# GpSimd's order around the group norm's power, and copies of the chain levels by plain transfers

### Which function is being tuned?

```python
x_aux = _cbs(x, w_sta, b_sta)
y1 = [x_aux]
for _ in range(3):
    y1.append(0.9 * _maxpool(y1[-1]) + 0.1 * (_sumpool(y1[-1]) / 25))
...
y = concat([_cbs(concat(y1), w_cv1, b_cv1), _cbs(concat(y2), w_cv2, b_cv2)])
a = conv1x1(ddwv(ddwh(dwv(dwh(y)))))            # depthwise taps, then w_c1
x = x + _cbs(y * a, w_cvend, b_cvend)           # input was _gn(x)
x = x + attention(_gn(x), w1, w2)               # _gn: (g - mean) / sqrt(var + 1e-5), 32 groups
```

### What does the change do?

GpSimd issues only the two copies of level 0 of image `i + 2` at the end of a step (`end=1`), and its seven further rounds in the next step, behind the power (`first=1`). ScalarE's copies of levels 1 and 2 (`begin_twos`) are gone; GpSimd issues a plain transfer from the level into `twos` in all levels, and the first accumulation waits for it.

```diff
@@ -131,8 +131,7 @@
         self.first_max = counted("first_max", MIX - 1)
         self.done = counted("done", 1 + MIX * (LEVELS - 1))
         self.summed = counted("summed", 6 * LEVELS)
-        self.twos_begun = counted("twos_begun", LEVELS - 1, 1 - LEVELS)
-        self.twos_in = counted("twos_in", 16, -16)
+        self.twos_in = counted("twos_in", 16 * LEVELS, -16 * LEVELS)
         self.boxes_in = counted("boxes_in", 16 * LEVELS, -16 * LEVELS)
         self.rows_added = counted("rows_added", 48 * LEVELS, -48 * LEVELS)
         self.rows_copied = counted("rows_copied", 16 * LEVELS, -16 * LEVELS)
@@ -192,11 +191,6 @@
     def load_ahead(self, sp, i, levels):
         sp.dma_start(self.inner_ahead(), levels[i].rearrange("p (h w) -> p h w", w=W)).then_inc(self.ahead_in.sem, 16)
 
-    def begin_twos(self, act, i, level):
-
-        wait(act, self.done, i, ready(level))
-        self.nc.scalar.copy(self.twos[:, PITCH - 2:PITCH + ROWS], self.middle[:, level - 1]).then_inc(self.twos_begun.sem, 1)
-
     def waited(self, pool, sig, i, k):
         wait(pool, sig, i, k)
         pool.sem_inc(self.gate, 1)
@@ -205,18 +199,16 @@
 
         source, boxes = (self.middle[:, level - 1], self.boxes) if level else (self.ahead, self.ahead_boxes)
         twos, before = self.twos, 48 * level
-        if n == 0 and level:
-            self.waited(pool, self.done, i, ready(level))
-        elif n == 0:
-            self.waited(pool, self.ahead_in, i, 16)
+        if n == 0:
+            if level:
+                self.waited(pool, self.done, i, ready(level))
+            else:
+                self.waited(pool, self.ahead_in, i, 16)
             pool.dma_start(twos[:, PITCH - 2:PITCH + ROWS], source[:, :]).then_inc(self.twos_in.sem, 16)
         if n == 0:
             pool.dma_start(boxes[:, PITCH:PITCH + ROWS], source[:, 2:2 + ROWS]).then_inc(self.boxes_in.sem, 16)
         elif n == 1:
-            if level:
-                self.waited(pool, self.twos_begun, i, level)
-            else:
-                self.waited(pool, self.twos_in, i, 16)
+            self.waited(pool, self.twos_in, i, 16 * level + 16)
             pool.dma_start(twos[:, PITCH - 2:PITCH + ROWS - 1], source[:, 1:2 + ROWS],
                            accum_op=ALU.add).then_inc(self.rows_added.sem, 16)
         elif n == 2:
@@ -244,8 +236,8 @@
             pool.dma_start(boxes[:, PITCH:ROWS], twos[:, 2 * PITCH:PITCH + ROWS],
                            accum_op=ALU.add).then_inc(self.columns_added.sem, 16)
 
-    def add_level(self, pool, i, level):
-        for n in range(ROUNDS):
+    def add_level(self, pool, i, level, first=0, end=ROUNDS):
+        for n in range(first, end):
             self.add_round(pool, i, level, n)
 
     def box_sum_step(self, pool, i, level, step):
@@ -1172,11 +1164,13 @@
                     wait(pool, norm, i - 1, 4)
                     nc.gpsimd.tensor_tensor(rstd[:, :], spread[:, :], keep["minus_half"][:, 0:CT], ALU.pow).then_inc(rstd_done.sem, 1)
                 if chained:
+                    if attn:
+                        chain.add_level(pool, i + 1, 0, first=1)
                     chain.add_level(pool, i + 1, 1)
                     chain.add_level(pool, i + 1, 2)
                 if ahead:
                     chain.waited(pool, chain.columns_added, i + 1, 48 * LEVELS)
-                    chain.add_level(pool, i + 2, 0)
+                    chain.add_level(pool, i + 2, 0, end=1)
 
             steps(pool, step)
 
@@ -1424,8 +1418,6 @@
                         if s == 0:
                             silu_cv(c)
                         centre_tap(n)
-                        if n == 1:
-                            chain.begin_twos(act, i + 1, 1)
                         if s == STAGES - 1 and c:
                             inputs_hi(c - 1)
                 elif conv:
@@ -1470,8 +1462,6 @@
                         if t == 1 and conv:
                             centre_tap(BEFORE + 1)
                         exponent(t)
-                        if chained and t == MIX_AT + 1:
-                            chain.begin_twos(act, i + 1, 1)
                         if t == TILES - 1:
                             turned_hi(t)
                         if conv and t and BEFORE + t + 1 < KT * STAGES:
@@ -1485,8 +1475,6 @@
                     scale_mixed(TILES - 1)
                 if conv:
                     inputs_hi(KT - 1)
-                if chained:
-                    chain.begin_twos(act, i + 1, 2)
                 if conv:
                     for m in range(KT):
                         gated_hi(m)
```

### Where does the old version spend its time?

One profiled execution on the slowest core, in us unless ns is written; L12 is line 12 of the kernel. 1 busy time (PEld: TensorE's weight loads), 2 busy tenths in 40 slices (PEclk: granted clock), 3 DMA queues, 4 the chain that ended last, 5 costly groups with the idle time before them and its releaser, 6 DMA issues.

```text
span 1593.9 us, 17759 instructions
## 1 busy us (share of the span) xinstructions
PE 1245.5 (78%) x6702; PEld 1051.4 (66%) x6702; DVE 1154.4 (72%) x1220; ACT 725.0 (45%) x780; POOL 301.0 (19%) x256
## 2 busy tenths in 40 slices
PE   3669887678299839994799559973998299999887
PEld 1269886456188627873688448763887288788677
DVE  7878885997399819981998379855986397797443
ACT  1257665633264326531654155334543264475243
POOL 1758585011101110111011101110011101100000
PEclk9779997789599968996799869985999699999999
DMA  7321245446415750576046613662265315600100
GB/s 272 134 53 80 82 147 161 103 96 161 97 29 124 191 126 6 119 190 139 14 114 184 137 31 84 177 148 56 56 165 151 82 35 142 154 1 1 53 1 27
DMA packets 73310, 164.23 MB, mean 103 GB/s; under 512 B 33200, under 2 KB 35888, under 8 KB 73264
## 3 DMA queue, kind: packets, MB, share of 16 engines
q0 software_dynamic: 25200, 97.11, 27.2%
q1 hardware_dynamic: 47360, 66.20, 12.5%
q10 hardware_dynamic: 704, 0.30, 0.1%
HBM read 40.80 MB, written 25.17 MB: 41 GB/s over the span
## 4 chain that ended last, share of the span: by engine, by line
DMA 30%; PE 22%; issue 16%; DVE 11%; ACT 2%; POOL 1%; POOLq 0%; DVEq 0%; ACTq 0%
PE slot L1275 12%; DMA boxes<-twos 10%; PE ps_level L1275 8%; DMA twos<-boxes 6%; DMA ahead_boxes<-twos 6%; DVE between L1533 3%; DMA twos<-ahead 3%; DMA twos<-ahead_boxes 3%; PE slot L1291 2%; DMA twos<-middle 2%; DVE a L1533 2%; DVE middle L318 1%; DVE pt_all L1537 1%; DVE f_all L1562 1%; DVE c_minus_max L1542 1%
## 5 line engine op out<-in xcount | busy, mean ns | idle before, releaser
L1275 PE MATMUL ps_level<-v_all,pt_all 128*128 128x256 f32 x1536 | 204.8, 291 | 10.1 <-DVE pt_all L1537 4.8
L1275 PEld LDWEIGHTS ps_level<-v_all,pt_all 128*128 128x128 f32 x1536 | 194.3, 196 | 15.2 <-DVE pt_all L1537 9.6
L1275 PE MATMUL slot<-f_all,k_w_hi 128*128 128x512 f32 x128 | 52.2, 534 | 181.8 <-ACT f_all L1442 162.2
L1275 PE MATMUL slot<-f_all,q_all 128*128 128x512 f32 x768 | 189.8, 397 | 0.0
L1275 PEld LDWEIGHTS slot<-f_all,k_w_hi 128*128 128x128 f32 x128 | 32.5, 267 | 196.3 <-ACT f_all L1442 164.9
L1533 DVE SCALAR_TENSOR_TENSOR a<-between,k_columns,a 128x992 f32<-128x992 f32 (+1 forms) x128 | 157.5, 1231 | 3.3 <-ACT a L1389 1.0
L1275 PEld LDWEIGHTS slot<-f_all,q_all 128*128 128x128 f32 x768 | 140.1, 188 | 28.0
L1618 DVE TENSOR_TENSOR c_shift<-gmean,c_rstd 128x2 f32<-128x2 f32 x8 | 1.3, 160 | 201.1 <-POOL c_rstd L1173 201.1
L1439 ACT ACTIVATE a<-x,c_shift,c_rstd 128x1024 f32<-128x1024 f32 x16 | 19.8, 1238 | 189.4 <-DVE c_shift L1618 189.4
L1537 DVE TENSOR_TENSOR pt_all<-slot,pt_all 128x1024 fp32r<-128x1024 f32 x64 | 77.9, 1218 | 38.5 <-ACT pt_all L1403 38.2
L1389 ACT ACTIVATE a<-between,k_columns 128x1024 f32<-128x1024 f32 x64 | 79.3, 1239 | 33.1 <-DVE between L1533 32.1
(11 more groups left out here) (198 smaller groups left out, 3005.3 us busy)
## 6 DMA issues: line engine op xcount, KB each, us to landing
levels<-x_all SPq DMA_DIRECT2D x32, 512.0 KB, 2.6
boxes<-twos POOLq DMA_DIRECT2D x28, 543.0 KB, 4.7
boxes<-twos POOLq DMA_DIRECT2D x28, 527.0 KB, 4.6
x_all<-in_x SPq DMA_DIRECT2D x8, 1024.0 KB, 13.4
f_all<-levels SPq DMA_DIRECT2D x8, 1024.0 KB, 7.7
x<-in_x SPq DMA_DIRECT2D x8, 1024.0 KB, 6.1
out<-x SPq DMA_DIRECT2D x8, 1024.0 KB, 6.0
twos<-boxes POOLq DMA_DIRECT2D x14, 561.0 KB, 4.0
```

What stands on the lines that cost most here:

```text
L1275: last = nc.tensor.matmul(out, lhs, rhs, start=(n == 0), stop=(n == len(parts) - 1))
```

### How long did it take before?

| | |
|---|---|
| median, three runs | 1590.08 us |
| profiled execution, its own time | 1595.74 us |
| its span | 1593.9 us |
| mean granted TensorE clock | 0.885 |
| TensorE, VectorE, ScalarE, GpSimd busy | 1245.5, 1154.4, 725.0, 301.0 us |
| VectorE idle before the shift (L1618), eight times | 201.1 us, all released by GpSimd's power |
| ScalarE idle before the normalised input (L1439) | 189.4 us |
| TensorE idle before the projections (L1275) | 162.2 us, released by ScalarE L1442 |
| DMA transfers in the chain of work that ended last | 30% of the span |

### Did it help?

The kernel now needs 11.6% less time.

The kernel after takes 1406.15 us (median of four runs, 1405.62 to 1406.74) against 1589.14 us for the kernel before in the same comparison: a ratio of 0.8839, 95% interval 0.8802 to 0.8875, or 183 us less. It was forecast at 1418 us, between 1400 and 1440.

A forecast was written before the change was run, and what follows sets the result against it. GpSimd's program order, with level 0's transfers ahead of the power, was taken to bound the steady images. 1590 - 174 + 5 = 1421 us, then 1418 us for a small gain in the first stretch; range 1400 to 1440 us.

The forecast's parts named there:

- Main cause: In steady images GpSimd issues all eight level-0 rounds before the power; VectorE idles 33.35 us, TensorE 25.49 us.
- The witness for what would remain: The stage from the power at 1259.06 to that at 1392.13, without level 0 in the way, takes 133.1 us.
- what TensorE regains: Before the projections, TensorE gains about 26 us idle and 2 us clock; 28 to 30 us an image, about 174 us.
- what the plain copies cost: Copy by transfer adds 2.3 us in level 2, partly hidden; about 1 us charged in each of seven images.
- a first stretch that would gain a little too: As the gaps close, the first stretch gains a little, taking the sum from 1421 to 1418 us.
- The room at the mixture: Level 0's accumulations, started after the power, need about 36 us; the mixture comes 42 us after, some 5 us to spare.
- The prediction's way to a slower kernel: Rounds stretch, VectorE waits at the mixture and later levels; 33 us return, copies add 32 us: 1622 us; slower 0.03.

### Why was the prediction right, and which of its terms were not?

**Main cause, foretold rightly.** GpSimd computed the group norm's power only after issuing all eight rounds of the next image's level 0, each behind the landing of the one before. In six images VectorE idled some 33 us for it, 201.1 us in all, and TensorE 181.8 us before the projections. With the seven later rounds behind the power these fell to 6.6 and 5.9 us. With the order changed alone, and ScalarE's copies kept, the kernel took 1393.2 us against 1589.9 us, so the order accounts for 196.7 us, more than the 183 us of the whole change. With three rounds ahead of the power in place of one, the idle time before the shift was 49.1 us in place of 6.6 us, and the one run took 50 us longer.

**The witness for what would remain.** The prediction took the one image that had no level 0 in its way, 133.1 us from power to power, as the sign of the pace without that wait; the images before it take 166.3 to 167.7 us. It held: after the change the image steps take 134.5 to 135.7 us from the second on, and with ScalarE's copies kept, 131.6 to 134.8 us. The agreement to a microsecond is partly chance, as that image's projections still began at the lower clock, behind a gap of their own (0.65 in their first 15 us).

**The step that was mis-sized: what TensorE regains.** The prediction gave TensorE 26 us of idle time and 2 us of clock in each image and took 28 to 30 us, 174 us in all. The order alone measured 196.7 us, 32.8 us an image. The prediction's own witness had said as much: some 34 us lie between 133.1 us and the other images. The idle time before the projections was 25.5 us for the half of the normalised input that ScalarE writes and 3 us more for VectorE's, about 29 us an image, and the clock was worth more than 2 us: TensorE's busy time fell by 26.5 us after the change, 4.4 us an image, 21.5 us of it in the projections (their multiplications with `k_w_hi` went from 534 to 406 ns each). In the first 15 us of the projections the granted clock was 0.63 to 0.70 before, beginning at 0.50, its 1.2 GHz level, and it is 1.00, 2.4 GHz, after. The Trainium skill, "TensorE: Matmul & The Clock Gate", Part 1, says that the gate is at the lower rate by default and that activity releases it. By that rule the trace agrees: 0.50 behind the idle stretch, 1.00 in the projections once TensorE comes to them busy.

**The second one: what the plain copies cost.** They were charged about 1 us in each of seven images, which the sum then took as 5 us, not 7. Measured in the new order, the full change is 12.9 us slower than the order alone, and in the old order the copies alone made the kernel 10.7 us slower (ratio 1.008, interval 1.0055 to 1.0104). That the first accumulation of the last level starts 2.3 us later was right: it came 1.3 us after GpSimd's first issue with ScalarE's copy and 3.6 us with the transfer in five of six images. The error lies in what follows. The later accumulation is issued behind the store of the output and no longer ahead of it, and takes 6.1 to 6.7 us in place of 4.4 to 4.8 us; the last level takes 10.6 us longer over six images. VectorE's wait for that level went from 9.0 to 23.5 us, TensorE's for the second sum from 14.9 to 30.4 us, and TensorE was busy 9.3 us longer, part of it at the lower clock behind that wait. How the 12.9 us divide between the late start, the stretched transfers and the clock was not isolated. One image, the first, has 5.6 us of the difference: there VectorE waits 6.45 us for the level and not 1.11 us, and one of its transfers, beside two loads of SyncE's, takes 9.6 us where it takes 6.6 to 6.8 us in the two images after it. Why it takes that long there is open.

So two terms were off in opposite directions, 23 us too little gained and about 8 us too little lost. A third, 3 us for a first stretch that would gain a little too, had no source: the first power comes at 388.7 us after the change, 389.7 us with the order alone and 391.6 us with the copies behind the power as well, so the traces can't tell 3 us there. The sum of the three (23 - 8 - 3) is the 12 us by which the forecast stood above the time measured. That it fell inside the range is in part luck: with the order's gain put right alone it would have been 1395 us, below the range.

**The room at the mixture.** Level 0's sums have to be there when VectorE joins them with the maxima, some 43 us after the power. The prediction gave them 5 us to spare after their late start (its 42 us were counted from the shift; from the power it was 43.4 us), and they have that: the mixture came 43.1 us after the power, with no wait. With the two copies put behind the power as well it came no later relative to the power, while GpSimd's idle time ahead of the next level shrank from 12.7 to 9.0 us. The prediction's way to a slower kernel, 1622 us with VectorE waiting at that mixture, did not come about for this reason.

### What carries over to other kernels?

When the idle time of a busy engine ends at a tiny instruction of an otherwise idle one, look at what that one does in program order before it: here 1 us of arithmetic stood behind transfers that GpSimd only had to issue and wait for, and they made it 33 us late. An image or iteration that lacks the suspected work shows the pace that remains; here it came nearer (some 34 us an image) than the sum of terms (28 to 30 us; measured 32.8 us). Price both halves of a change apart: here the better kernel is the one with the new order and ScalarE's copies, 1393 us, since ScalarE had the time and the transfer's latency lay on the path.

### What did the runs show of the hardware?

A short gap before the projections cost three quarters of the clock that a long one cost. With gaps of 28 us and more in six images the multiplications with `k_w_hi` took 534 ns each, with gaps of 3.9 to 5.0 us there 512 ns, and with none there 406 ns; their time together with the `k_w_lo` ones was 79.7, 74.6 and 58.2 us. With ScalarE's copies kept and the new order, four images had a gap of 1.46 us there, and the mean was 413 ns. So of a long gap in TensorE's work the last few microseconds are worth more than the first, and an estimate from idle time alone comes out too low: three rounds of level 0 ahead of the power in place of one cost 27.0 us of idle time and 21.7 us of busy time.

A transfer that copies 128 x 1090 values within the on-chip memory needed 2.5 us, at most 2.84 us, from the end of GpSimd's issues to the release of the next one in the last level, where ScalarE's copy of the same values took 1.10 us. The accumulating transfers behind it in the last level stretched as well, in the image shown to 6.42 and 6.79 us against 4.6 us for most, while SyncE stored the output, loaded the next input and then loaded two stored levels. The Trainium skill, "Trainium Kernel Development and Optimization", Key Constraints, says that transfers issued from SyncE, ScalarE and GpSimd all run on the same 16 DMA engines and interleave. The trace agrees in part: the two stretched ones have such a transfer beside them, but so has the one of 4.89 us between them, and with the order alone the accumulation issued 1.3 us ahead of the store took 4.71 us. There the store was the slower one: the stores' median is 6.0 us with the order alone and 4.7 us with the full change. The chain of waits of the kernel after, in that level:

```profile
750.75 3.04 DMA twos<-middle
...
754.68 6.42 DMA twos<-middle
...
761.68 4.89 DMA boxes<-twos
...
767.13 6.79 DMA boxes<-twos
...
778.56 4.64 DMA twos<-boxes
```

SyncE's timeline there, with the store of the output, the load of the next input and the two loads of levels:

```profile
753.22 0.41 SPq L1145 DMA_DIRECT2D out<-x  x1
758.03 0.38 SPq L1148 DMA_DIRECT2D x<-in_x  x1
767.76 0.34 SPq L361 DMA_DIRECT2D q_all<-levels  x1
768.29 0.37 SPq L365 DMA_DIRECT2D f_all<-levels  x1
```
